# Loading the neighbour counts in layer 0's last pair, and multiplying eight of ten tiles of four aggregation chunks at layer 0's end

**Profile.** The page is one execution under the profiler, slowest core; times in us unless marked ns, Lnnn a source line. Parts: engine busy times, 40 slices in busy tenths (PEclk is TensorE's granted clock), DMA queues, the critical chain, the costliest instruction groups (busy, mean ns, idle before and its releaser), DMA issues. The chain is left out here.

```text
span 980.8 us, 13813 instructions
## 1 busy us (share of the span) xinstructions
PE 794.9 (81%) x4007; PEld 600.6 (61%) x4008; DVE 606.9 (62%) x1188; ACT 312.2 (32%) x483; POOL 187.4 (19%) x186
## 2 busy tenths in 40 slices
PE   3878877895999999999850599977999769988295
PEld 1444443474757767676620488856777559988274
DVE  8999896734357677555652232235888775658663
ACT  1999895211212031221214144223010022226510
POOL 0343333032221222211103000001333400220000
PEclk9999997997899898989865799989999979999598
DMA  1455553532000000000001430012000002000032
GB/s 37 94 82 120 110 91 61 140 82 92 1 1 0 0 0 0 0 1 1 1 0 44 131 129 0 0 64 86 1 0 0 0 1 65 1 1 2 2 105 103
DMA packets 24213, 40.37 MB, mean 41 GB/s; under 512 B 7580, under 2 KB 14329, under 8 KB 24175
## 3 DMA queue, kind: packets, MB, share of 16 engines
q1 hardware_dynamic: 19153, 26.17, 8.6%
q0 software_dynamic: 3072, 8.39, 6.1%
q10 hardware_dynamic: 1950, 5.33, 1.6%
HBM read 23.18 MB, written 8.33 MB: 32 GB/s over the span
## 5 line engine op out<-in xcount | busy, mean ns | idle before, releaser
L756 PE MATMUL B<-right,left 125*128 (+2 forms) x417 | 92.5, 362 | 16.7 <-DVE right L472 10.0
L1174 PE MATMUL A<-CTf,high 125*128 125x512 f32 (+1 forms) x240 | 62.9, 372 | 43.1 <-DVE low L1301 31.8
L348 POOL DMA_DIRECT2D totals<-block_out x64 | 56.7, 1063 | 112.7 <-DMA totals<-block_out 66.2
L472 DVE TENSOR_SCALAR right<-iota_h,record 125x1250 f16 (+1 forms) x139 | 76.0, 547 | 0.0
L1423 PE MATMUL Z<-W1h,agh 128*125 128x512 f32 x160 | 65.1, 407 | 11.6 <-DVE W1l L1506 7.0
L1174 PEld LDWEIGHTS A<-CTf,high 125*128 125x128 f32 x240 | 42.0, 203 | 52.0 <-DVE low L1301 32.7
L756 PEld LDWEIGHTS B<-right,left 125*128 (+1 forms) x417 | 38.3, 102 | 54.3 <-issue 23.6
L1951 PE MATMUL H<-qT_high,guT_high 128*128 128x250 f32 (+1 forms) x240 | 68.9, 287 | 1.6 <-DVE qT_low L1621 1.6
L848 PE MATMUL Y<-WT_high,xT_high 128*125 128x512 f32 x160 | 68.0, 425 | 0.0
L1951 PE MATMUL H<-qT_high,guT_low 128*128 128x250 f32 (+1 forms) x240 | 67.3, 280 | 0.0
L1951 PE MATMUL H<-qT_low,guT_high 128*128 128x250 f32 (+1 forms) x240 | 67.3, 280 | 0.0
(11 more groups left out here) (247 smaller groups left out, 1767.5 us busy)
## 6 DMA issues: line engine op xcount, KB each, us to landing
totals<-block_out POOLq DMA_DIRECT2D x64, 128.0 KB, 4.1
out<-X SPq DMA_DIRECT2D x20, 250.0 KB
ct_dram<-ct_stage ACTq DMA_DIRECT2D x10, 312.5 KB
w1raw<-in_L_gnn_W SPq DMA_DIRECT2D x6, 512.0 KB, 4.2
X<-in_x SPq DMA_DIRECT2D x6, 500.0 KB
CT<-ct_dram SPq DMA_DIRECT2D x2, 1250.0 KB
X<-in_x ACTq DMA_DIRECT2D x4, 500.0 KB
CT<-in_L_ffn_w_gate SPq DMA_DIRECT2D x1, 1536.0 KB, 6.5
```

Of the source, the lines that this page charges most:

```text
L348: pool.dma_start(totals[lanes, par], block_out[32 * part - 32:32 * part, q], accum_op=ALU.add).then_inc(added_up[par][q], 16)
L472: return dve.tensor_scalar(right[odd][:, slot, :].rearrange("p a d -> p (a d)"), iota_h[0:P, 0:N], record[:, bass.ds(t, 1), 1:2].rearrange ...
L756: ins = pe.matmul(out[:, at:at + size], lhs, right[odd][:, slot, at:at + size].rearrange("p a d -> p (a d)"), start=start, stop=stop)
L1174: ins = pe.matmul(out[:, at:at + size], part[:, i, :], row[:, at:at + size], start=(i == 0 and part is high), stop=(i == TILES - 1 and par ...
```

**Starting point.**

| what | before |
|---|---|
| time, median of 3 (lowest to highest) | 982.2 us (981.8 to 988.21) |
| profiled execution: its time / its span | 982.59 us / 980.8 us |
| PE, DVE, ACT, POOL busy | 794.9, 606.9, 312.2, 187.4 us |
| granted TensorE clock, mean of the span | 0.903 |
| L1174, aggregation matmuls: high part (240) / low part (240), busy | 62.9 / 62.3 us |
| ACT: values, one tile (L1279) / rounding of a chunk (L1284) | 0.479 us each in a group / 1.275 us |
| DVE: remainder of a chunk (L1301) / sum into AG (L1307) / conversion of a count tile (L1295) | 1.482 / 1.460 / 0.822 us |
| POOL: zeroing of AG (L1268) | 8.4 us |

**Task.**

```python
# x: (1250, 1024) f32; src, dst: 21250 edges (self loops included); layer 1's edges are the same
x = x + _L0_gnn_ref(_layernorm(x), edge_weight, L0_gnn_bias, edge_index)    # dense 1024 x 1024 from sparse weights
x = x + _L0_ffn_ref(_layernorm(x), ...)                                     # encoder, 8 experts (top 2), decoder, sigmoid, norm
x = x + _L1_gnn_ref(_layernorm(x), edge_index, L1_gnn_W, L1_gnn_b)          # relu(D^-1/2 A D^-1/2 (x W) + b)
x = x + _L1_ffn_ref(_layernorm(x), w_gate, w_up, w_down)                    # quantised feed-forward
```

**Modification.** The counts are loaded once layer 0's last wide products are done, and converted in the last pair, six tiles by ScalarE and four by VectorE. At layer 0's end TensorE multiplies tiles 0 to 7 of the chunks 0 to 3 into three banks, one for each column group, and ScalarE copies them to `AG`. `aggregate` adds tiles 8 and 9 of those four chunks and does the four other chunks whole, in straight-line code instead of a loop; the zeroing of `AG` is gone. `aggregate_rest` runs after `aggregate` instead of before it, and adds to `AG`. `CTf`, `CT`, `AG` and the early buffers get places in memory that layer 0's weights and turned values have left.

```diff
+AHEAD, AHEAD_TILES = 4, 8
+COLUMNS = ((0, 512), (512, 512), (1024, N - 1024))
...
+        CT_PIECES, BY_ACT = (0, 3, 6, TILES), 6
+        def early_bank(c):
+            return (Y[0], Y[1], TR[0])[c]
...
@@ SyncE, end of layer 0's block @@
+            sp.wait_ge(y_ready, 4 * PAIRS)
+            sp.wait_ge(x_biased, PAIRS)
+            for sem in ct_out:
+                sp.wait_ge(sem, 16 * (CHUNKS // 2) + 16)
+            for sem, first, last in zip(ct_in, CT_PIECES, CT_PIECES[1:]):
+                sp.dma_start(CT[:, :, first:last, :],
+                             ct_dram.rearrange("p c (t d) -> p c t d", t=TILES)[:, :, first:last, :]).then_inc(sem, 16)
...
@@ VectorE, the last pair (n is None) @@
+            def last_counts():
+                dve.wait_ge(ct_in[2], 16)
+                for i in range(BY_ACT, TILES):
+                    halves, whole = count_tile(i)
+                    dve.tensor_copy(whole, halves).then_inc(ct_by_dve, 1)
+            def early_remainder(c):
+                dve.wait_ge(early_high_ready, c + 1)
+                if c >= 2:
+                    dve.wait_ge(early_ready, 3 * (c - 1))
+                dve.tensor_tensor(early_low[c % 2][:, :, :], early_values[c % 2], early_high[c % 2][:, :, :].bitcast(F32),
+                                  ALU.subtract).then_inc(early_low_ready, 1)
                 else:
+                    last_counts()
+                    early_remainder(0)
                     decoded(p, (0, 1))
                 decoded(p, (2, 3))
+                if n is None:
+                    early_remainder(1)
...
@@ norm 3, the sum into X @@
+                if n is None:
+                    early_remainder(2)
                 norm(step, p, 4, lambda s: tile_of(X, 2 * p + s))
+                if n is None:
+                    early_remainder(3)
...
@@ TensorE, behind the last pair @@
+            pe.sem_inc(early_taken, 3)
+            pe.wait_ge(y_free, 4 * PAIRS + 2)
+            pe.wait_ge(ct_by_act, BY_ACT)
+            pe.wait_ge(ct_by_dve, TILES - BY_ACT)
+            for c in range(AHEAD):
+                pe.wait_ge(early_low_ready, c + 1)
+                for n, (at, size) in enumerate(COLUMNS):
+                    pe.wait_ge(early_taken, 3 * c + n + 1)
+                    for i in range(AHEAD_TILES):
+                        row = CTf[:, i, :, :].rearrange("p c d -> p (c d)")[:, at:at + size]
+                        for part in (early_high, early_low):
+                            ins = pe.matmul(early_bank(n)[:, 0:size], part[c % 2][:, i, :], row, ...)
+                    ins.then_inc(early_ready, 1)
...
@@ ScalarE @@
+            def first_counts():
+                for i in range(BY_ACT):
+                    if i in CT_PIECES:
+                        act.wait_ge(ct_in[CT_PIECES.index(i)], 16)
+                    halves, whole = count_tile(i)
+                    act.activation(whole, halves, ACT.Identity).then_inc(ct_by_act, 1)
+            def early_value(c):
+                if c == 0:
+                    act.wait_ge(scaled, PAIRS - 1)
+                if c >= 2:
+                    act.wait_ge(early_low_ready, c - 1)
+                for i in range(AHEAD_TILES):
+                    ins = act.activation(early_values[c % 2][:, i, :], X[:, i, 128 * c:128 * c + 128], ACT.Identity,
+                                         scale=scale4[:, i:i + 1], bias=shift4[:, i:i + 1])
+                ins.then_inc(early_valued, 1)
+                act.wait_ge(early_valued, c + 1)
+                if c >= 2:
+                    act.wait_ge(early_ready, 3 * (c - 1))
+                act.activation(early_high[c % 2][:, :, :], early_values[c % 2], ACT.Identity).then_inc(early_high_ready, 1)
+            def take_early(c):
+                ...
+                for n, (at, size) in enumerate(COLUMNS):
+                    act.wait_ge(early_ready, 3 * c + n + 1)
+                    act.activation(AG[:, c, at:at + size], early_bank(n)[:, 0:size], ACT.Identity).then_inc(early_taken, 1)
                 act.activation(share[:, :, :], lead[:, :, :], ACT.Sigmoid).then_inc(share_ready, 1)
+                if n is None:
+                    first_counts()
+                    early_value(0)
                 f = computed(p, 11)
...
@@ the four decoder sigmoids @@
+                    if n is None and part == 1:
+                        early_value(1)
             pairs(act, prologue, body)
+            for c in range(AHEAD):
+                if c + 2 < AHEAD:
+                    early_value(c + 2)
+                take_early(c)
...
@@ aggregate, TensorE: unit 0 is tiles 8 and 9 of the chunks 0 to 3, the units 1 to 4 are the chunks 4 to 7 whole @@
+            for u in range(UNITS):
+                pe.wait_ge(low_ready, u + 1)
+                for f in (range(AHEAD) if u == 0 else (AHEAD + u - 1,)):
+                    if f >= 2:
+                        pe.wait_ge(agg_done, f - 1)
+                    ...
+                    ins.then_inc(agg_ready, 1)
...
@@ aggregate, VectorE @@
+            remainder(0)
+            remainder(1)
+            for f in range(AHEAD):
+                take(f)
+            for u in range(2, UNITS):
+                remainder(u)
+                take(finished(u - 2))
+            for f in range(finished(UNITS - 2), KD):
+                take(f)
...
@@ program @@
+            aggregate(nc, X, CTf, AG, GU, w1raw, scale4, shift4, a["L1_gnn_W"], a["L1_ffn_w_gate"], a["L1_ffn_w_up"])
+            aggregate_rest(nc, X, CTf, ct_dram, AG, scale4, shift4, passes)
+            layer1_gnn(nc, X, GU, room_at, w1raw, AG, dinv, scale5, shift5, largest, a["L1_gnn_W"], a["L1_gnn_b"])
```

More of the change, by code:

```diff
@@ L54 @@
 MAGIC = 12582912.0
+CTF_AT, CT_AT, AG_AT, EARLY_AT, GU_AT, ROOM = 0, 51200, 51200, 76800, 91200, 115776
+AHEAD, AHEAD_TILES = 4, 8
+COLUMNS = ((0, 512), (512, 512), (1024, N - 1024))
 def wait_at(eng, sem, value):
@@ L92, in sems, with build_and_layer0 @@
     return [ctx.enter_context(nc.semaphore(n)) for n in names]
-def build_and_layer0(nc, src, dst, weight, dst_rows, x, layer0_weights, X, ident, WT, ct_dram, deg, dinv, deg_dram,
-                     scale4, shift4, passes):
+def build_and_layer0(nc, src, dst, weight, dst_rows, x, layer0_weights, X, ident, WT, room_at, CTf, AG, ct_dram, deg,
+                     dinv, deg_dram, scale4, shift4, passes):
     (bias0, enc_W, enc_b, s2c_W, s2c_b, rW1, rb1, rW2, rb2, We1, be1, We2, be2, c2s_W, c2s_b,
@@ L192, in build_and_layer0 @@
             be2r = sb(nc, freed, "be2r", [P, EX * M1])
+        CT = nc.alloc_sbuf_tensor_at("CT", [P, CHUNKS, TILES, 128], I16, offset=room_at + CT_AT)
+        early = [nc.alloc_sbuf_tensor_at(f"early{n}", [P, AHEAD_TILES, 128], F32R, offset=room_at + EARLY_AT + 4096 * n)
+                 for n in range(4)]
+        early_high, early_low = early[0:2], early[2:4]
+        early_values = [xn2[:, n, :].rearrange("p (i d) -> p i d", d=128) for n in range(2)]
+        assert EARLY_AT + 4 * 4096 <= turned_at + 2 * 4 * KD * PAIR - room_at
         mixed, moe, moeT, spikT = dec[:, :, 0:EX * M1], dec[:, :, EX * M1:EX * M1 + M1], contT, flatT
@@ L217, in build_and_layer0 @@
         f_done = sems(nc, ctx, "f_done0", "f_done1")
+        ct_in = sems(nc, ctx, "ct_in0", "ct_in1", "ct_in2")
+        (ct_by_act, ct_by_dve, early_valued, early_high_ready, early_low_ready, early_ready, early_taken) = sems(
+            nc, ctx, "ct_by_act", "ct_by_dve", "early_valued", "early_high_ready", "early_low_ready", "early_ready",
+            "early_taken")
+        CT_PIECES, BY_ACT = (0, 3, 6, TILES), 6
         xn1_high = sems(nc, ctx, "xn1_high")[0]
@@ L240, in pairs, with count_tile @@
             body(LAST, None, None)
+        def count_tile(i):
+            return CT[:, :, i, :], CTf[:, i]
+        def early_bank(c):
+            return (Y[0], Y[1], TR[0])[c]
         def is_first(p):
@@ L311, in _ @@
             sp.wait_ge(late_in, 16 * LATER)
+            sp.wait_ge(y_ready, 4 * PAIRS)
[5 more added lines that the diff above has]
+                             ct_dram.rearrange("p c (t d) -> p c t d", t=TILES)[:, :, first:last, :]).then_inc(sem, 16)
+            for sem in ct_in:
+                sp.wait_ge(sem, 16)
         @block.gpsimd
@@ L968, in _ @@
             pairs(pe, prologue, body)
+            pe.sem_inc(early_taken, 3)
[9 more added lines that the diff above has]
+                        for part in (early_high, early_low):
+                            ins = pe.matmul(early_bank(n)[:, 0:size], part[c % 2][:, i, :], row,
+                                            start=(i == 0 and part is early_high),
+                                            stop=(i == AHEAD_TILES - 1 and part is early_low))
+                    ins.then_inc(early_ready, 1)
         @block.scalar
@@ L1039, in computed @@
                 return F[u % 2]
+            def first_counts():
[16 more added lines that the diff above has]
+                    act.wait_ge(early_ready, 3 * (c - 1))
```

(156 more changed lines are left out.)

**Estimate beforehand.** The order of work, with TensorE at its end, was taken to set the time. From the decoder's end the terms summed to 113 us instead of 144, 31 us less: 952 us, between 943 and 966 us in 8 of 10 cases.

**Effect.** Faster: a run takes 3.8% less time than it did.

| what | before | after |
|---|---|---|
| time, median (lowest to highest) | 983.93 us (981.8 to 988.21, 4 runs) | 946.19 us (944.61 to 950.88, 4 runs) |
| ratio to before, 95% interval | | 0.9621 (0.9577 to 0.9664) |
| span of the profiled execution | 980.8 us | 943.8 us |
| granted TensorE clock, mean of the span | 0.903 | 0.92 |
| PE / DVE / ACT / POOL busy, us | 794.9 / 606.9 / 312.2 / 187.4 | 793.3 / 604.7 / 324.7 / 178.3 |

The change takes 37.7 us off, 3.8%. TensorE's busy time is the same to 1.6 us: it does the same products and waits less. The kernels of the experiments were timed later, two beside a median of before of 985.52 us (two early chunks, and the skipped block put back) and two beside one of 984.45 us; their ratios are to those.

A forecast was written before the change was run, and what follows sets the result against it.

The forecast's parts named there:

- The counts, loaded once the last wide products are done: Late layer 0: count loads start near 455 us, take the 34 us of before, and land by 490 us.
- The conversions and the first chunk's staging: Last pair: six conversions plus values fit ScalarE's 12.96 us wait, four plus a remainder VectorE's 6.89 us; decoder keeps its time.
- TensorE starts the early tiles directly behind the decoder: End of layer 0: TensorE goes from the decoder's last product, at 507.6 us, straight into the early tiles.
- the layer-norm tail: End of layer 0: the second set of values delays this tail by about 3 us, hidden behind TensorE.
- the tiles multiplied early: Directly behind the decoder: 32 aggregation tiles on TensorE, 38 us of the new path.
- their two stalls: Among the early tiles: ScalarE rounds the next chunk before it frees a bank, twice, 3.6 us together.
- the block end: On the new path behind the early tiles: one block end, 0.5 us.
- the staging of the next values: Ahead of the aggregation stage's products: staging of the late tiles, 6.3 us.
- the 48 tiles left for the aggregation stage: Aggregation stage: 48 tiles on TensorE, 57 us.
- the last copy: End of the aggregation, after its tiles: 1.5 us.
- The block that is skipped by a branch: Moved behind the aggregation, ahead of layer 1: about 6.5 us of the new path.
- The other side: Stalls and new gap hold TensorE at half clock through some 40 tiles: adds 40 us, 991 us; no separate chance given.

**Why the prediction was right, but for one term.**

The main cause of the 37.7 us (983.93 to 946.19 us) is that TensorE waits less between layer 0's decoder and layer 1: 43.1 us before, 9.9 us after, 33 of the 35.5 us by which that stretch became shorter. It has two parts of about the same size. With the early counts alone, and all products in the aggregation stage, the kernel took 964.18 us against 984.45 us of before: loading and converting in the last pair took away the waits for counts, and 25.5 us of waiting were left. The early products fill most of that and bring the rest. A smaller part is the clock, which the prediction had counted only as a risk: without the waits for counts the same 480 products took 94.4 us instead of 99.1 us, and with the change, which has two new stalls, 96.9 us.

The prediction gave 952 us (943 to 966). Its steps:

- The counts, loaded once the last wide products are done, land by 490 us, ahead of their conversion. Right: the transfers were over by 485 us, and the conversions waited for no transfer.
- The conversions and the first chunk's staging (its values, computed and split into two parts) fit into the idle time of ScalarE and VectorE in the last pair, and the decoder keeps its time. Right: ScalarE's wait ahead of the decoder's input shrank from 12.96 to 2.06 us, VectorE's ahead of the decoder's result from 6.89 to 2.82 us, and the decoder's first product came at 498.22 us instead of 497.74.
- TensorE starts the early tiles directly behind the decoder; the layer-norm tail is about 3 us later and hidden. Right: the first early product came at 506.90 us; the tail's first statistics came at 510.77 instead of 508.25 us and its last instruction ended at 524.33 instead of 520.68 us, while TensorE had early tiles until 549.4 us.
- The terms for the tiles multiplied early (38 us), their two stalls (3.6 us), the block end (0.5 us), the staging of the next values (6.3 us), the 48 tiles left for the aggregation stage (57 us) and the last copy (1.5 us) measured 38.9, 3.6, 0.3, 5.6, 58.0 and 1.5 us.
- The block that is skipped by a branch, moved behind the aggregation, costs about 6.5 us there. This is the term that was mis-sized: it measured 1.7 us, so 31 us were forecast for the stretch and 35 came. The 6.5 us are the gap behind layer 0 in the kernel before, where the block stood (520.68 to 527.23 us, the next stage's first load; its first computing instruction came at 527.83 us), and had been put down to this block. With the block put back to that place alone the kernel took 946.86 us, the same as with it behind the aggregation (946.19 us). Most of the old gap belongs to layer 0 itself: its block ends 5.6 us after GpSimd's last instruction, and in the kernel without early products, memsets that keep GpSimd busy for another 5.3 us at that point made the time longer by 5.0 us (969.17 us against 964.18 us without them), with the same 5.6 us behind the last memset. The skip itself costs 1.2 us. With the change GpSimd is done at 524.3 us and TensorE works until 549.4 us, so that this end has passed by then: 0.29 us lie between layer 0's last work and the aggregation's first.
- The other side, TensorE held at the half clock through some 40 tiles (991 us), did not come. After the gap of 6.27 us a tile's six matmuls took 2.27 and 2.14 us for the first two tiles and 1.16 us from the fourth on; after the first stall of 1.78 us a chunk's 32 matmuls of 512 columns took 9.14 us, after the second 7.50 us. The granted clock was 0.93 from 520 to 540 us and 1.00 from 562 to 613.4 us.

The Trainium skill's page "TensorE: Matmul & The Clock Gate" (What's actually happening) gives TensorE's clock two levels, 1.2 and 2.4 GHz, set by how busy the array has been. The trace agrees with the levels: the granted clock was 0.50 from 485 to 495 us, 1.2 GHz, and 1.00 from 562 to 613.4 us, 2.4 GHz. A tile took 2.14 against 1.16 us, a factor of 1.84, a little under the 2 between the levels.

Past two chunks, more early tiles brought nothing that the times show. With two early chunks instead of four the kernel took 944.52 us, the same within the spread, and the stretch from the decoder to layer 1 was 113.9 us instead of 118.6: TensorE's early work already reaches past the layer-norm tail, and the two stalls are gone. The other 1.5 us between the spans, and the rest of the distance between forecast and measurement, are within the spread of the runs (981.8 to 988.21 us before) and were not traced further.

**What to carry to other kernels.**

A stage that starts with a load, a conversion and a barrier has a start-up cost on the bottleneck engine; look in the stage before it for idle time of the engines that do the start-up (here 12.96 us of ScalarE and 6.89 us of VectorE), and hand the bottleneck so much of the next stage's work as covers its wait (here two chunks did as well as four). The Trainium skill's page "Perfetto Trace Analysis" (Optimization Strategies) says to keep the matmul engine in use and to work on the engines that it waits for. The trace agrees: the change was worth 37.7 us with TensorE's busy time the same to 1.6 us. Before a gap at a block's end is priced, find the engine that closes the block: the last instruction on the bottleneck's path may not be it.

**What the runs showed of the hardware.**

The block of layer 0 ended 5.6 us after GpSimd's last recorded instruction in three kernels (no early products, two early chunks, no early products but three memsets on GpSimd), with the end of that instruction at 523.66, 525.69 and 527.91 us, although ScalarE's last work of layer 0 ended at 511.97, 528.49 and 511.09 us there. What takes these 5.6 us is open. It is not a price of every block: layer 1's block ended 786.42 - 785.81 = 0.6 us after GpSimd's last instruction in the kernel before. A block that every engine skips on a loaded register cost about 1.2 us: the gap ahead of the aggregation was 0.29 us without it and 1.46 us with it, the gap behind the aggregation 1.69 us with it and 0.50 us without.
